# A scan and feed-forward kernel: the loop over the middle units written out, with another table of slots

**Profiler page.** The page is one execution under the profiler, slowest core; times in us unless marked ns, Lnnn a source line. Parts: engine busy times, 40 slices in busy tenths (PEclk is TensorE's granted clock), DMA queues, the critical chain, the costliest instruction groups (busy, mean ns, idle before and its releaser), DMA issues.

```text
span 865.0 us, 12659 instructions
## 1 busy us (share of the span) xinstructions
PE 738.6 (85%) x4036; PEld 551.2 (64%) x4036; DVE 677.7 (78%) x1015; ACT 450.1 (52%) x959; POOL 624.7 (72%) x445
## 2 busy tenths in 40 slices
PE   3377632998999989997997989997999799998997
PEld 2132212887578756885686847875688578847883
DVE  4799899989997999789976899799979967632220
ACT  5768746663666455654765366645665434201010
POOL 3689968889898978798889678797989866550000
PEclk8597865999999999999999899999999999998999
DMA  8466568896569655885578446775687667622420
GB/s 311 160 216 224 206 203 252 252 266 208 139 185 249 204 163 158 242 284 159 125 233 241 150 133 179 233 256 152 169 234 231 171 159 223 210 54 99 146 73 24
DMA packets 58789, 163.85 MB, mean 189 GB/s; under 512 B 6864, under 2 KB 7248, under 8 KB 58720
## 3 DMA queue, kind: packets, MB, share of 16 engines
q1 hardware_dynamic: 33808, 72.28, 25.6%
q10 hardware_dynamic: 17856, 65.02, 21.5%
q0 software_dynamic: 7056, 25.69, 15.9%
HBM read 124.43 MB, written 12.85 MB: 159 GB/s over the span
## 4 chain that ended last, share of the span: by engine, by line
PE 39%; DVE 26%; issue 14%; POOL 11%; ACT 8%; DVEq 1%; ACTq 0%; SPq 0%; POOLq 0%; DMA 0%
PE ps L514 24%; PE ps L494 10%; DVE st L1055 7%; DVE st L1036 5%; POOL st L851 5%; DVE st L1050 4%; ACT ps_da L689 2%; POOL st L858 2%; PE ps L446 2%; DVE ps L962 2%; PE ps L418 2%; POOL acc L869 1%; PE ps L432 1%; POOL gate L889 1%; DVE gu L1101 1%
## 5 line engine op out<-in xcount | busy, mean ns | idle before, releaser
L851 POOL TENSOR_TENSOR st<-st,crow 128x1024 f32<-128x1024 f32 x128 | 312.4, 2449 | 70.2 <-DVE st L1055 65.2
L514 PE MATMUL ps<-xhigh,whigh 128*128 128x256 f32 x1024 | 323.7, 316 | 34.8 <-DVE gu L1101 18.5
L689 ACT ACTIVATE ps_da<-delta,decay 128x255 f32<-128x255 f32 (+1 forms) x512 | 220.6, 468 | 164.1 <-DVE st L1055 90.4
L514 PE MATMUL ps<-xlow,whigh 128*128 128x256 f32 x1024 | 292.7, 286 | 2.8 <-issue 2.8
L514 PE MATMUL ps<-xhigh,wlow 128*128 128x256 f32 x1024 | 292.7, 286 | 0.0
L494 PE MATMUL ps<-wd,gu 128*128 128x512 f32 x512 | 239.3, 599 | 13.5 <-DVE x L1107 11.8
L514 PEld LDWEIGHTS ps<-xhigh,whigh 128*128 128x128 f32 x1024 | 199.0, 194 | 59.0 <-issue 31.0
L514 PEld LDWEIGHTS ps<-xlow,whigh 128*128 128x128 f32 x1024 | 199.2, 195 | 16.7 <-issue 16.7
L514 PEld LDWEIGHTS ps<-xhigh,wlow 128*128 128x128 f32 x1024 | 198.7, 194 | 2.8 <-issue 2.8
L1055 DVE TENSOR_TENSOR_SCAN st<-ps_da,carry,st 128x256 f32<-128x256 f32 x256 | 175.3, 733 | 2.2 <-DVE st L1036 1.7
L1036 DVE TENSOR_TENSOR st<-ps_du,brow 128x1024 f32<-128x1024 f32 x128 | 154.5, 1207 | 4.7 <-issue 3.1
(11 more groups left out here) (92 smaller groups left out, 577.7 us busy)
## 6 DMA issues: line engine op xcount, KB each, us to landing
wlow<-low_parts ACTq DMA_DIRECT2D x124, 512.0 KB, 4.2
acc<-st POOLq DMA_DIRECT2D x49, 512.0 KB, 6.6
brow<-bc_rows SPq DMA_DIRECT2D x64, 256.0 KB, 5.4
crow<-bc_rows SPq DMA_DIRECT2D x64, 256.0 KB, 4.0
xch<-in_x SPq DMA_DIRECT2D x4, 1024.0 KB, 7.9
wd<-in_w_gu SPq DMA_DIRECT2D x8, 512.0 KB, 8.8
low_parts<-wd SPq DMA_DIRECT2D x8, 512.0 KB, 5.0
x<-in_x SPq DMA_DIRECT2D x8, 512.0 KB, 5.4
```

The lines of the kernel that those rows point to most:

```text
L514: mm = nc.tensor.matmul(bank[:, i * L:(i + 1) * L], weights, data[:, k, :], start=(k == 0 and m == 0), stop=(k == DT - 1 and m == 2))
L689: a = nc.scalar.activation(ps_da[i][:, e, 1 - h:], delta[h][:, et, 1 - h:], ACT.Exp, scale=decay[:, et, n:n + 1])
L851: nc.gpsimd.tensor_tensor(s[:], s[:], crow[n // 2 % 2][:, n % 2:n % 2 + 1, :].broadcast_to([P, ET, L]), ALU.mult).then_inc(scaled, 1)
```

**Starting point.**

| what | value |
|---|---|
| time, median of 3 runs | 868.26 us |
| the profiled execution's own time | 866.83 us |
| its span in the profile | 865.0 us |
| TensorE busy in products | 738.6 us (85%) |
| VectorE busy | 677.7 us (78%) |
| GpSimd busy | 624.7 us (72%) |
| ScalarE busy | 450.1 us (52%) |
| chain that ended last, by engine | TensorE 39%, VectorE 26%, issue 14%, GpSimd 11%, ScalarE 8% |

**Task.**

```python
# x: (4, 512, 512), ctx: (4, 512, 256), all float32
z = layernorm(x)                                  # gate of the scan
xi = in_proj_w @ ctx                              # 512 channels, per batch (channel, time)
u = silu(causal_conv4(xi) + conv_b)
dt_lo, Bm, Cm = split(x_proj_w @ u, (16, 16, 16))
delta = softplus(dt_proj_w @ dt_lo + dt_proj_b)
# scan over 512 times, 16 states for each channel
state = state * exp(delta * A) + delta * u * Bm
y = sum_n(state * Cm) + D * u
x = x + (y * silu(z)).T
h = layernorm(x)
x = x + (silu(h @ w_gate.T) * (h @ w_up.T)) @ w_down.T   # 2048 hidden
```

**Modification.** The loop over units 3 to 6 is replaced by a loop in the generating program, so that all ten units are written out with constant counts. The tables of slots get other numbers, and unit 2 has a phase of its own (a sixth entry). Nothing else is computed, and the products are the same in number.

```diff
-TILE_SLOTS = ((8, 9, 9, 10, 11, 12, 12, 13, 14, 14, 15, 16, 17, 18, 19, 19),
-              (6, 7, 7, 8, 8, 9, 9, 10, 10, 11, 11, 12, 12, 13, 13, 15),
-              (8, 9, 10, 11, 12, 13, 14, 15, 16, 17, 18, 19, 20, 21, 22, 22),
-              (8, 9, 9, 10, 11, 12, 12, 13, 14, 14, 15, 16, 17, 18, 19, 19))
-DOWN_SLOTS = (((10, 11, 12, 12, 13, 14, 14, 14, 15, 15, 17, 18, 19, 19, 20, 20),
-               (10, 10, 10, 10, 10, 11, 11, 12, 12, 13, 13, 14, 14, 15, 15, 15),
+TILE_SLOTS = ((8, 8, 9, 10, 10, 12, 12, 13, 14, 14, 15, 16, 16, 18, 19, 19),
+              (5, 6, 6, 8, 8, 9, 9, 10, 10, 11, 11, 12, 12, 14, 14, 15),
+              (7, 8, 11, 12, 13, 13, 14, 14, 17, 17, 18, 18, 20, 21, 22, 24),
+              (7, 7, 8, 10, 10, 11, 12, 12, 14, 14, 15, 16, 16, 18, 19, 19))
+DOWN_SLOTS = (((12, 12, 12, 12, 13, 14, 15, 15, 16, 16, 16, 16, 16, 19, 20, 20),
+               (9, 10, 10, 11, 12, 12, 12, 12, 13, 14, 14, 14, 15, 15, 15, 15),
                (10, 11, 12, 13, 14, 15, 16, 17, 18, 19, 20, 21, 22, 23, 24, 25),
-               (10, 11, 12, 12, 13, 14, 14, 14, 15, 15, 17, 18, 19, 19, 20, 20)),
-              ((20, 21, 21, 22, 22, 22, 22, 22, 22, 22, 23, 23, 23, 23, 23, 23),
-               (16, 16, 16, 16, 16, 16, 16, 16, 16, 16, 17, 17, 17, 18, 18, 18),
+               (9, 10, 12, 12, 13, 14, 14, 14, 17, 17, 17, 19, 19, 19, 19, 20)),
+              ((21, 21, 22, 22, 23, 23, 23, 23, 23, 23, 23, 23, 23, 23, 23, 24),
+               (16, 16, 16, 16, 16, 16, 17, 17, 18, 19, 19, 19, 19, 19, 20, 22),
                (26, 26, 26, 26, 26, 26, 26, 26, 26, 26, 26, 26, 26, 26, 26, 26),
-               (20, 21, 21, 22, 22, 22, 22, 22, 22, 22, 23, 23, 23, 23, 23, 23)))
+               (21, 21, 21, 21, 22, 22, 22, 22, 22, 22, 22, 23, 23, 23, 23, 24)))
...
-NTURN_SLOTS = ((5, 6), (5, 5), (5, 6), (5, 6), (5, 6))
-XPROJ_SLOT = 9
-DT_SLOT = (10, 11)
+NTURN_SLOTS = ((4, 4), (4, 4), (4, 4), (4, 4), (4, 4), (4, 4))
+XPROJ_SLOT = 8
+DT_SLOT = (9, 10)
 TAKE_IN_SLOT = (4, 6)
-NORM_Y_SLOTS = ((5, 5), (4, 4), (5, 5), (5, 5), (5, 5))
-TAKE_NORM_SLOTS = ((7, 7), (5, 5), (7, 7), (7, 7), (7, 7))
+NORM_Y_SLOTS = ((4, 4), (4, 4), (4, 4), (4, 4), (4, 4), (4, 4))
+TAKE_NORM_SLOTS = ((5, 5), (4, 4), (5, 5), (5, 5), (5, 5), (5, 5))
...
-ROWS_SLOT = 10
-ACC_SLOT = 10
-SOFT_SLOT = (11, 12)
-SOFT_EXP_SLOT = 13
-SOFT_LN_SLOT = 14
+ROWS_SLOT = 9
+ACC_SLOT = 9
+SOFT_SLOT = (10, 11)
+SOFT_EXP_SLOT = 12
+SOFT_LN_SLOT = 13
 STEP_SLOT = 14
-RSTD_Y_SLOTS = (3, 2, 3, 3, 3)
-RSTD_Z_SLOT = 2
+RSTD_Y_SLOTS = (2, 2, 2, 2, 2, 2)
+RSTD_Z_SLOT = 5
 SILU_Z_SLOT = 8
-ADD_Y_SLOTS = ((1, 2), (1, 2), (1, 2), (1, 2), (1, 2))
-STATS_Y_SLOTS = (3, 2, 3, 3, 3)
-CONV_SLOT = ((4, 4, 4), (7, 7, 7))
-STATS_Z_SLOT = 2
-TAKE_LOW_SLOTS = ((7, 7), (5, 5), (7, 7), (7, 7), (7, 7))
+ADD_Y_SLOTS = ((2, 3), (2, 3), (2, 3), (2, 3), (2, 3), (2, 3))
+STATS_Y_SLOTS = (3, 3, 3, 3, 3, 3)
+CONV_SLOT = ((4, 4, 4), (6, 6, 7))
+STATS_Z_SLOT = 0
+TAKE_LOW_SLOTS = ((6, 6), (4, 4), (6, 6), (6, 6), (6, 6), (6, 6))
 SILU_U_SLOT = 8
-FINISH_SLOTS = ((4, 8), (4, 8), (0, 4), (10, 15), (4, 8))
-GATE_SLOT = 1
+FINISH_SLOTS = ((4, 9), (4, 9), (0, 8), (12, 14), (4, 9), (4, 9))
+GATE_SLOT = 0
...
-        def schedule(eng, unit):
-
-            unit(0, 0, False)
-            unit(0, 1, False)
-            unit(1, 0, False)
-            with eng.Fori(0, BATCH - 2) as i:
-                unit(i + 1, 1, True)
-                unit(i + 2, 0, True)
-            unit(BATCH - 1, 1, False)
-            unit(BATCH, 0, False)
-            unit(BATCH, 1, False)
+        def schedule(unit):
+
+            for u in range(UNITS + 2):
+                unit(u // HALVES, u % HALVES)
...
-        def phase(u, inside):
-
-            return 0 if inside or 1 < u < UNITS - 1 else 4 if u <= 1 else u - UNITS + 2
+        def phase(u):
+
+            return u - UNITS + 2 if u >= UNITS - 1 else 4 if u <= 1 else 5 if u == 2 else 0
```

More of the change, by code:

```diff
@@ L33 @@
 POOL_SPLITS, POOL_LATE_SPLITS, DVE_SPLITS = (0, 1, 2, 4, 6, 8), (9, 10, 11, 12, 13, 14, 15), (3, 5, 7)
-TILE_SLOTS = ((8, 9, 9, 10, 11, 12, 12, 13, 14, 14, 15, 16, 17, 18, 19, 19),
[3 rows of a table removed]
-DOWN_SLOTS = (((10, 11, 12, 12, 13, 14, 14, 14, 15, 15, 17, 18, 19, 19, 20, 20),
[1 row of a table removed]
+TILE_SLOTS = ((8, 8, 9, 10, 10, 12, 12, 13, 14, 14, 15, 16, 16, 18, 19, 19),
[3 rows of a table added]
+DOWN_SLOTS = (((12, 12, 12, 12, 13, 14, 15, 15, 16, 16, 16, 16, 16, 19, 20, 20),
[1 row of a table added]
                (10, 11, 12, 13, 14, 15, 16, 17, 18, 19, 20, 21, 22, 23, 24, 25),
[3 rows of a table removed]
[3 rows of a table added]
                (26, 26, 26, 26, 26, 26, 26, 26, 26, 26, 26, 26, 26, 26, 26, 26),
[1 row of a table removed]
-YTURN_SLOTS = ((1, 2), (1, 2), (1, 2), (1, 2), (1, 2))
[1 row of a table added]
+YTURN_SLOTS = ((1, 2), (1, 2), (1, 2), (1, 2), (1, 2), (1, 2))
 IN_SLOT = (3, 5)
-NTURN_SLOTS = ((5, 6), (5, 5), (5, 6), (5, 6), (5, 6))
-XPROJ_SLOT = 9
-DT_SLOT = (10, 11)
+NTURN_SLOTS = ((4, 4), (4, 4), (4, 4), (4, 4), (4, 4), (4, 4))
+XPROJ_SLOT = 8
+DT_SLOT = (9, 10)
 TAKE_IN_SLOT = (4, 6)
-NORM_Y_SLOTS = ((5, 5), (4, 4), (5, 5), (5, 5), (5, 5))
-TAKE_NORM_SLOTS = ((7, 7), (5, 5), (7, 7), (7, 7), (7, 7))
+NORM_Y_SLOTS = ((4, 4), (4, 4), (4, 4), (4, 4), (4, 4), (4, 4))
+TAKE_NORM_SLOTS = ((5, 5), (4, 4), (5, 5), (5, 5), (5, 5), (5, 5))
 TANH_U_SLOT = 8
@@ L86, in wait @@
 def wait(eng, sem, count):
-    if not isinstance(count, int) or count > 0:
+    if count > 0:
         eng.wait_ge(sem, count)
@@ L238, in build, with stages, due @@
         block = stack.enter_context(nc.Block())
-        def schedule(eng, unit):
-            unit(0, 0, False)
-            unit(0, 1, False)
-            unit(1, 0, False)
-            with eng.Fori(0, BATCH - 2) as i:
-                unit(i + 1, 1, True)
-                unit(i + 2, 0, True)
-            unit(BATCH - 1, 1, False)
-            unit(BATCH, 0, False)
-            unit(BATCH, 1, False)
-        def stages(u, inside):
-            scans, prepares = inside or u < UNITS, inside or u < UNITS - 1
-            turns, downs = inside or 0 <= u - 1 < UNITS, inside or 0 <= u - 2 < UNITS
+        def schedule(unit):
+            for u in range(UNITS + 2):
+                unit(u // HALVES, u % HALVES)
+        def stages(u):
+            scans, prepares = u < UNITS, u < UNITS - 1
+            turns, downs = 0 <= u - 1 < UNITS, 0 <= u - 2 < UNITS
             return scans, prepares, turns, downs
-        def phase(u, inside):
-            return 0 if inside or 1 < u < UNITS - 1 else 4 if u <= 1 else u - UNITS + 2
-        def due(slots, u, n, inside, lag=0):
+        def phase(u):
+            return u - UNITS + 2 if u >= UNITS - 1 else 4 if u <= 1 else 5 if u == 2 else 0
+        def due(slots, u, n, lag=0):
             found = []
             for back in (1, 2):
-                if inside or 0 <= u - back < UNITS:
-                    own = slots[3] if not inside and u - back == 0 else slots[2] if not inside and u - back == UNITS - 1 else slots[1] if not inside and (
+                if 0 <= u - back < UNITS:
+                    own = slots[3] if u - back == 0 else slots[2] if u - back == UNITS - 1 else slots[1] if (
                         u - back == UNITS - 2) else slots[0]
@@ L272, in in_bank @@
         def in_bank(u, i):
-            return 2 if isinstance(u, int) and u == 0 and i == 1 else TURN_BANK
+            return 2 if u == 0 and i == 1 else TURN_BANK
         def dt_bank(u, i):
-            return 0 if isinstance(u, int) and u == 0 and i == 1 else TURN_BANK
+            return 0 if u == 0 and i == 1 else TURN_BANK
         @block.sync
@@ L293, in load_x2 @@
             def load_x2(u, h):
-                if isinstance(u, int) and u < 2:
+                if u < 2:
                     sp.wait_ge(low_stored[h], 16)
@@ L354, in _, with unit @@
                 load_raw(tile)
-            def unit(b, h, inside):
+            def unit(b, h):
                 u = HALVES * b + h
-                scans, prepares, _, downs = stages(u, inside)
+                scans, prepares, _, downs = stages(u)
                 for jp in range(PAIRS):
-                    if prepares and jp == 0 and (inside or u > 0):
+                    if prepares and jp == 0 and u > 0:
                         load_ctx(u + 1)
@@ L371, in unit @@
                         load_xch(b + 1)
-                    if not inside and u == 0:
+                    if u == 0:
                         if HIGH_FIRST + 4 + jp < HT:
@@ L379, in unit @@
                             load_x2(0, 0)
-                    if not inside and u == 1:
+                    if u == 1:
                         if jp < LOWS // 2:
@@ L395, in unit @@
                         load_x2(u, h)
-            schedule(sp, unit)
+            schedule(unit)
             sp.wait_ge(rows_stored, 16 * UNITS)
@@ L407, in project_in @@
                 if i == 1:
-                    wait(pe, conv_step, 2 * (TAPS - 1) * u + TAPS - 1 if not isinstance(u, int) or u > 0 else 0)
```

(95 more changed lines are left out.)

**Predicted.** The prediction took TensorE to bound the kernel where the change acts. It summed 868.3 - 6.5 (loop turn) - 1 (entry and exit) - 8 (table) = 852.8 us, predicting 853 us, 8 times in 10 between 839 and 865 us.

**Effect.** The edit saved 3.4% of the run time.

The kernel after takes 840.42 us (median of 4 runs, 837.13 to 841.64) against 869.18 us for the kernel before on the same chip: ratio 0.9661, 95% interval 0.962 to 0.9702.

The account below looks back on a forecast made before the run.

Parts of the forecast that it names:

- The turn of the loop: Turn from the loop's first iteration to its second: about 6.5 us, gone when written out; entering and leaving, 1 us together.
- A fifth of TensorE's 41 us idle: TensorE's waits ahead of gate and up products, down products and transposes, 160 to 840 us: new slots return about 8 us.
- TensorE bounds the kernel where the change acts: From 160 to 840 us TensorE is seldom idle; about 41 us is the most better slots could return there.
- The start, up to 150 us: Up to 150 us the kernel waits for weights and splits, which the table hardly moves; nothing counted.
- The last unit's tiles start a slot earlier: Last unit, part of the table's term: its tiles start a slot earlier, within the estimated 8 us.
- The strongest way to a slower time: Feeds and down products before their gu block TensorE's queue; waits grow 18 us, giving 879 us; chance of slower 0.09.

**Why the prediction was right in its direction and short in its size.**

The forecast was 853 us, some 15 us less than before; the kernel took 840.42 us, 28.8 us less. The main cause of the 28.8 us is twofold, and each part was measured alone. Writing the loop out with the old tables brought 868.51 to 857.74 us, 10.8 us; the new tables brought the rest, to 840.42 us, 17.3 us (14.0 us with the loop kept, 854.55 us). Between the two written-out kernels, with old and with new tables, the profiles differ by 17.2 us: units 2 to 6 gave 14.0 us, unit 7 6.9 us and what follows 1.6 us, and the start took 5.2 us. In units 3 and 4, which fell together from 181.3 to 175.0 us, the waits of the engines for each other's tiles became shorter: VectorE's for the tanh of a tile that TensorE had not finished from 13.6 to 4.6 us, TensorE's for VectorE's products (`gu`) and finishing adds from 8.8 to 1.6 us; waits of TensorE for other steps, 4.8 us, came up in their place. With them went the low clock: 0.98 on the mean there with the old tables, with stretches at 0.50 (1.2 GHz) behind TensorE's long waits, and 1.00 (2.4 GHz) with the new. That these waits went with the gain is measured; which of the moved slots removed which wait is not shown.

- *The turn of the loop costs about 6.5 us, entry and exit 1 us together.* Right in mechanism, somewhat small: written out with the old tables the kernel was 10.8 us faster by the medians, 8.0 us by the profiled spans. Unit 5 alone fell from 98.3 to 90.0 us. The forecast took the 6.5 us from the distance of one recurring stretch of the chain, so all that the turn cost on the path is in them. It explained them by two gaps of 2.59 and 2.75 us inside one tile; the first stands ahead of the tile, and behind the second TensorE's clock fell to half, which cost 2.5 us more and was not named.
- *A fifth of TensorE's 41 us idle comes back through the table, about 8 us.* This is the term that was mis-sized: the tables gave 17.3 us on top of the written-out loop. The share was a guess, and that 840.42 us still lies in the range of 839 to 865 us, 1.4 us from its end, is luck. The 41 us also held 2.6 us of the turn's own gaps, and 18.5, not nearly all, of the 23.8 us ahead of the gate and up products were a wait for gu. All idle time ahead of TensorE's groups, from 160 us to 25 us before the end, fell from 45.5 to 27.6 us; without the turn's 5.4 us that leaves 12.5 us for the table, about three tenths. And the forecast took the products to keep their time; in units 3 to 6 TensorE was busy 5.3 us less with the new tables than with the old written out (7 products of 1996 fewer), where its clock no longer fell. Unit 7's 6.9 us had no number of their own in the estimate.
- *TensorE bounds the kernel where the change acts.* Not settled. TensorE and VectorE each run in order and wait for each other's tiles. Of units 3 to 6, written out with the old tables, TensorE was busy 93 to 95% and VectorE 89 to 93%; now it is 96% and 94 to 96%. Some 3.4 us of TensorE and 4.3 us of VectorE are idle in each of units 3 and 4, so neither has much room.
- *The start, up to 150 us, hardly moves.* So far it holds: the ninth of the 16 states of unit 1 is scanned from 150.9 us before and from 152.8 us after. But behind it time is lost that the forecast left out: unit 1 ends at 208.1 us instead of 201.1 us. With the old tables written out it ended at 202.9 us, with tiles and down products alone changed at 208.1 us, with the other steps alone at 203.9 us; with the new tables and only the projections put back at 203.7 us, with only transposes, norms and statistics put back at 210.4 us. Which step pays was not isolated.
- *The last unit's tiles start a slot earlier.* The last stretch behind unit 7 gave only 1.7 us. Unit 7, in which the tiles of unit 6 run, gave 6.8 us (104.2 to 97.4 us); written out with old tables it kept 104.3 us, with tiles and down products alone changed it took 100.9 us, with the other steps alone 105.2 us. So half of this part comes with those slots alone; the other steps alone bring none of it.
- *The strongest way to a slower time: tiles placed ahead of their inputs block the queue, 879 us.* It did not happen in the whole table, but it is real: with only the tiles, down products and finishing adds changed the kernel took 886.64 us, TensorE's wait for gu ahead of the tiles of units 3 and 4 was 10.4 us (4.4 us with the old tables written out, 0.5 us after) and VectorE's for the tanh 17.0 us.

In the splits that were tried the new table gains only as a whole. Written out with the tiles, down products and finishing adds alone changed it takes 886.64 us, with the other steps alone 868.53 us, against 857.74 us with no slot changed. The kernel after with the projections a slot later: 873.24 us; with transposes, norms and statistics put back: 866.39 us. One coupling is shown: the second step projection waits for ScalarE to read the first; at slots 9 and 10 two tiles stand between them and no wait is seen, at slots 10 and 11 TensorE waits 1.83 us at a place that the new table leaves empty of tiles. A second: the adds wait 4.1 us in two units for transposes that stand behind five down products, unless they are a slot later too. What the 26 us of the norms' part consist of beyond that was not taken apart.

**What to carry to other kernels.**

In a kernel whose engines hand tiles round a ring, each in its own order, add up by units of work: compare the idle time of each engine in a unit and look which waits went when the unit became shorter. That a unit is as long as one engine's work plus its idle time does not name the engine to feed; here it held for VectorE and GpSimd alike. Slots of several engines move together: a table that gains 17 us here loses 11 or 29 us when half of it is used, so one step moved by itself can mislead about the direction. The loop of long iterations with its one turn cost 8 to 11 us here, with stalls on three engines at once, and TensorE then paid again by its clock; in the kernel written out with the old tables it did so behind waits of 2.18 and 3.37 us for VectorE, so a wait can cost more than its length.

**What the runs showed that was not expected.**

The turn of the loop stopped the engines differently: 6.09 us on ScalarE, 5.3 us in two pieces on TensorE with four products between, 3.11 us on VectorE, and on GpSimd nothing that is put down to issue; nine instruction packets were loaded in 14 us there, against one in the same stretch of straight code. With the loop kept and the new tables the turn cost 8.7 us, and the first unit of the loop was 3.1 us longer than written out, the next 1.4 us shorter; what entering it cost is not shown.

A new wait came with the new tables: VectorE's state input waits for GpSimd's accumulating DMA, 2.0 us in units 3 and 4, and such transfers make 3% of the chain that ends last. It does not come from the units being shorter, for with only the tiles and down products changed, in the longest units of all, it is 3.0 us. What it costs was not tested.
